# Scores of two attention heads issued in turn, chunk by chunk, on two row tiles with three rotating banks

## The chip, the cores and the metric

The kernel runs on one core of one Trainium2 chip. The metric is device time in microseconds (us) of one execution, as the median of several; lower is better.

## The reference, cut to what matters

The reference is a small hybrid block over `x` of shape (4, 512, 128): a causal softmax attention with 16 heads, a mixture-of-experts layer, a retention layer and the mixture-of-experts layer again. The change touches the softmax attention alone:

```python
Q = _normalize((x @ W_q.T).reshape(b, t, 16, 4));  K = _normalize(...)
Qn = _normalize(jnp.einsum('bthd,hde->bthe', Q, W_nudge))
scores = jnp.einsum('bqhd,bkhd->bhqk', Qn, K) * SCALE + k_bonus    # per key and head
scores = jnp.where(causal, -jnp.inf, scores)
attn = jax.nn.softmax(scores, axis=-1)
out = jnp.einsum('bhqk,bkhv->bqhv', attn, V).reshape(b, t, 16 * 64)
return out @ W_out.T
```

## The kernel before, in words

Each engine runs its own list of instructions, written out by hand; semaphores named in `S[...]` order the engines among each other. The softmax attention is a loop of 16 steps (`STEPS`), a step being one batch entry `b` and one group `g` of four heads. Within a step the heads form two pairs, p = 0 and p = 1.

**Scores.** `qkt` holds the turned queries and keys of the four heads of a step, in bf16, each head on 32 partitions of its own (rows 32g to 32g+31: three parts of each operand plus the bonus and the maximum). The 512 keys of a head make four blocks of 128; key block k only meets queries from 128k on, so the matmuls are 512, 384, 256 and 128 columns wide. They are put into three chunks, `CHUNKS`: key block 0 (512 columns), key blocks 1 and 3 (384 and 128), key block 2 (256). `scores(pe, te, s, g)` issues the three chunks of one head, chunk c into PSUM bank c (`SB[c]`), line 811. Ahead of each chunk it waits on `expd` until the exponentials of the same chunk of the head before have read that bank.

**Exponentials.** `attn_act` on ScalarE does one `activation` for each chunk (line 901), head after head, into `probs`. Ahead of a head it waits on `denned`, until the denominators of the step before that used the same part of `probs` are done.

**Masks and sums.** `attn_pool` on GpSimd zeroes the blocks on the diagonal with an `affine_select` for each chunk (line 933), increments `masked` once after the third one of a head, drains, and adds two key blocks of that head into `first_two` (line 938). VectorE adds the other two key blocks to that (`sums`, lines 972 and 975).

**Averages.** `average(pe, te, s, p, tiles)`, line 822, multiplies the exponentials with V for the key blocks in `tiles`; the two heads of a pair stand on two column tiles of 64 columns. It waits on `masked` for both heads of the pair, and on `normed` for its bank. `denominators` (line 834) multiplies ones with the sums, `project` (line 844) multiplies the normed output of a pair with the output weights, `turn` (line 799) turns the operands of the next step, and VectorE copies them to `qkt` (`operands`, line 989) once the last scores of the step have been issued. `norm` (lines 958 to 967) on VectorE turns and inverts the denominators and scales the output.

**Order on TensorE.** In a step: turn (s+1); average (s, pair 0, blocks 0 and 1); scores of head 2; average (blocks 2 and 3); scores of head 3; denominators of pair 0; project pair 1 of the step before; average (s, pair 1, blocks 0 and 1); scores of head 0 of step s+1; average (blocks 2 and 3); scores of head 1 of step s+1; denominators of pair 1; project pair 0.

**Routing between the heads.** From the second batch entry on, the routing of the mixture of experts of the batch entry before runs in the gaps: turns and scores on TensorE in the third step of a batch entry and counts in the fourth; statistics, normalising and the picking of experts on VectorE; gated rows on ScalarE; and, in steps 9 to 15, indirect DMAs issued by GpSimd (`scatter_pool`, line 464), two in each step, both in its second pair.

Of the kernel before, what the change touches and what calls it, by code (L numbers as in the profile page):

```python
# [6 lines left out]
def hybrid_block_kernel(nc: bass.Bass, x_in: bass.AP, w_qk: bass.AP, w_qk_rows: bass.AP, fold: bass.AP,  # L7
# [11 lines left out]
    P = 128  # L19
    B, T, D = x_in.shape  # L20
# [3 lines left out]
    HG = 4  # L24
    NG = H // HG
    assert NG >= 3
    STEPS = B * NG
# [4 lines left out]
    SLOT = 32  # L32
# [23 lines left out]
    with ctx:  # L56
# [69 lines left out]
        probs = sb("probs", [P, PB, SPAN])  # L126
# [327 lines left out]
        def scatter_pool(pool, f, q, pairs):  # L454

            if 0 in pairs:
                pool.wait_ge(S["routed"], sum(len(GROUPS[e]) for e in range(f)) + q + 1)
                pool.wait_ge(zeroed[f], 16)
            for i in pairs:
                t, k = i // 2 + GROUPS[f][q][0] * TT, i % 2  # L460
                c = k * NT + t
                if k == 0:
                    pool.wait_ge(S["rows_gated"], f * NT + t + 1)
                nc.gpsimd.indirect_dma_start(xg[f][:, :], bass.IndirectOffsetOnAxis(slots[:, c:c + 1], 0),  # L464
                                             rows_of[f][t // TT][:, k, t % TT, :], None)\
                    .then_inc(S["scattered"], 16)
# [333 lines left out]
                                        identb[:, :])  # L800
            last.then_inc(S["turned"], 1)

        def scores(pe, te, s, g):

            row = slice(SLOT * g, SLOT * (g + 1))
            if g == 0:
                pe.wait_ge(S["operands"], s + 1)
            for c in range(3):
                pe.wait_ge(S["expd"], 12 * s + 3 * g + c + 1)
                for k, off in CHUNKS[c]:  # L810
                    last = te.matmul(SB[c][:, off:off + T - k * P], qkt[row, 1, k * P:(k + 1) * P],  # L811
                                     qkt[row, 0, k * P:T], start=True, stop=True)
                last.then_inc(S["scored"], 1)

        def average(pe, te, s, p, tiles):

            if 0 in tiles:
                pe.wait_ge(S["masked"], HG * s + 2 * p + 2)
                pe.wait_ge(S["normed"], 2 * s + p + 1)
            for k in tiles:  # L820
                for i in range(2):
                    te.matmul(OB[p][DV * i:DV * (i + 1), k * P:T], Vs[:, s, k, 2 * p + i, :],  # L822
                              probs[:, 2 * p + i, BLK[k]:BLK[k] + T - k * P], start=(k == 0), stop=(k == TT - 1))
# [27 lines left out]
        def attn_pe(pe):  # L851
            te = nc.tensor
            pe.wait_ge(S["loads_late"], 7 * 16)
            turn(te, 0)
            keep_clock(1)
            scores(pe, te, 0, 0)
            scores(pe, te, 0, 1)
            for s in range(STEPS):
                b, g = s // NG, s % NG
                if s < STEPS - 1:  # L860
                    pe.wait_ge(S["operands"], s + 1)
                    if b > 0 and g == 3:
                        pe.wait_ge(S["sc_out"], b)
                    elif b > 1 and g == 0:
                        pe.wait_ge(S["cnt_out"], b - 1)
                    turn(te, s + 1)
                if s == 0:
                    keep_clock(2)
                average(pe, te, s, 0, (0, 1))
                scores(pe, te, s, 2)  # L870
                average(pe, te, s, 0, (2, 3))
                scores(pe, te, s, 3)
                denominators(pe, te, s, 0)
                if s > 0:
                    project(pe, te, s - 1, 1)
                average(pe, te, s, 1, (0, 1))
                if s < STEPS - 1:
                    scores(pe, te, s + 1, 0)
                if b > 0 and g == 2:
                    route_turn_pe(pe, 0, b - 1, TURN_A)  # L880
                average(pe, te, s, 1, (2, 3))
                if s < STEPS - 1:
                    scores(pe, te, s + 1, 1)
                if b > 0 and g == 2:
                    route_score_pe(pe, 0, b - 1, TURN_A)
                denominators(pe, te, s, 1)
                if b > 0 and g == 3:
                    route_count_pe(pe, 0, b - 1, TURN_A)
                project(pe, te, s, 0)
            project(pe, te, STEPS - 1, 1)  # L890

        def attn_act(act):
            se = nc.scalar
            act.sem_inc(S["expd"], 3)

            def exps(s, g, reuse=True):
                if reuse:
                    act.wait_ge(S["denned"], 2 * s + g // 2 - 1)
                for c in range(3):
                    act.wait_ge(S["scored"], 12 * s + 3 * g + c + 1)  # L900
                    se.activation(probs[:, g, 512 * c:512 * c + WIDTH[c]], SB[c][:, 0:WIDTH[c]],  # L901
                                  ACT.Exp).then_inc(S["expd"], 1)

            for s in range(STEPS):
                b, at = s // NG, s % NG
                for g in range(HG):
                    exps(s, g, s > 0)
                    if at == 3 and b > 0 and g == 0:
                        route_turned_act(act, 0, b - 1, TURN_A)
                    elif at == 3 and b > 0 and g == 1:  # L910
                        route_scored_act(act, 0, b - 1, TURN_A)
                    elif at == 0 and b > 1 and g == 1:
                        route_counted_act(act, 0, b - 2, TURN_A)
                        route_gates_act(act, 0, b - 2)
                    elif at == 0 and b > 1 and g > 1:
                        route_rows_act(act, 0, b - 2, (g - 2,))
                    elif at == 1 and b > 1 and g < 2:
                        route_rows_act(act, 0, b - 2, (2 + g,))
            route_counted_act(act, 0, B - 2, TURN_A)
            route_gates_act(act, 0, B - 2)  # L920

        def attn_pool(pool):
            ge = nc.gpsimd

            def mask(s, g):

                for c, at, n in ((0, BLK[0], 1), (1, BLK[1], 2), (2, BLK[2], 1)):
                    pool.wait_ge(S["expd"], 12 * s + 3 * g + c + 4)
# [7 lines left out]
                last.then_inc(S["masked"], 1)  # L936
                pool.drain()  # L937
                ge.tensor_tensor(first_two[:, g, :], probs[:, g, P:T], probs[:, g, BLK[1]:BLK[1] + T - P], ALU.add)\  # L938
                    .then_inc(S["summed"], 1)

            for s in range(STEPS):
                b, at = s // NG, s % NG
                for g in range(HG):
                    mask(s, g)
                    if b > 0 and at == 1 and g == 1:
                        route_power_pool(pool, 0, b - 1)
                    if b > 1 and at > 0 and g > 1:
                        scatter_pool(pool, 0, b - 2, (2 * (at - 1) + g - 2,))
                    elif b > 2 and at == 0 and g > 1:
                        scatter_pool(pool, 0, b - 3, (4 + g,))  # L950

        def attn_dve(dve):
            dve.sem_inc(S["normed"], 2)
# [1017 lines left out]
```

## Time and profile before

| | us |
|---|---|
| median of 3 runs | 691.39 |
| lowest and highest | 688.1, 698.26 |
| the profiled execution | 698.73 |
| its span, first to last instruction | 696.9 |

The profiled execution lies at the upper end of the timed runs. A busy share is a mean over the whole span; the softmax attention takes the stretch from about 99 to 328 us of it.

### The profile page before, as it was taken

The numbers are of one execution on the slowest core, as the hardware profiler recorded it, in microseconds if no ns is written. First come the engines' busy times: TensorE is split into PE (matmuls) and PEld (weight loads), VectorE is DVE, ScalarE is ACT, GpSimd is POOL, SyncE is SP. The second block draws the span as 40 slices with busy tenths as digits, with TensorE's granted clock in tenths as the row PEclk, the third lists the DMA queues.
The fourth block names the chain that finished last, engine by engine and source line by source line (L and its number), as shares of the span: only waits on it lengthen the run. The fifth ranks groups of instructions, "written<-read, shape, count | busy, mean of one in ns | idle before, by whom it ended". The sixth has DMA issues, their size and how long they took to land.

```text
span 696.9 us, 14039 instructions
## 1 busy us (share of the span) xinstructions
PE 579.2 (83%) x3882; PEld 370.9 (53%) x3883; DVE 415.8 (60%) x1244; ACT 294.1 (42%) x777; POOL 362.9 (52%) x567
## 2 busy tenths in 40 slices
PE   0788689999999889888859999988867979499990
PEld 0434234455544454445539889345435666398880
DVE  5478855667688757767545554365355675455543
ACT  1578424434535334432334555125424334155550
POOL 6377556556646765764543556322133466535560
PEclk9979899999999989998998999999879678989995
DMA  8999300000000000000012222400000001122226
GB/s 293 382 378 378 109 0 2 1 1 1 1 2 1 12 9 8 13 10 16 32 38 70 76 77 64 132 1 1 2 0 2 9 31 43 49 72 81 76 62 189
DMA packets 40359, 47.44 MB, mean 68 GB/s; under 512 B 4464, under 2 KB 27632, under 8 KB 40048
## 3 DMA queue, kind: packets, MB, share of 16 engines
q1 hardware_dynamic: 35696, 37.30, 16.4%
q0 software_dynamic: 4608, 9.48, 4.0%
q8 instruction: 26, 0.43, 0.3%
q14 instruction: 29, 0.24, 0.1%
HBM read 16.16 MB, written 30.60 MB: 67 GB/s over the span
## 4 chain that ended last, share of the span: by engine, by line
PE 55%; DVE 14%; POOL 7%; ACT 7%; issue 7%; DMA 3%; POOLq 3%; DVEq 2%; SPq 1%; ACTq 0%
PE bank L1275 12%; PE bank L822 9%; PE bank L1283 5%; ACT probs L901 4%; PE bank L811 4%; POOL slot_rows L464 3%; PE bank L1641 3%; PE bank L834 3%; PE bank L844 2%; PE bank L1267 2%; POOLq L937 2%; PE bank L498 2%; POOL probs L933 2%; PE bank L1083 2%; PE bank L1654 2%
## 5 line engine op out<-in xcount | busy, mean ns | idle before, releaser
L901 ACT ACTIVATE probs<-bank 128x512 f32<-128x512 f32 (+1 forms) x192 | 87.1, 529 | 130.0 <-PE bank L811 128.1
L1196 POOL DMA_INDIRECT results<-big,homes x80 | 76.6, 958 | 77.2 <-ACT big L1338 76.3
L1275 PE MATMUL bank<-big,probs 128*128 128x128 f32 x640 | 94.6, 293 | 1.4
L933 POOL TENSOR_SCALAR_AFFINE_SELECT probs<-probs 128x128 f32<-128x128 f32 (+1 forms) x192 | 60.5, 339 | 65.8 <-ACT probs L901 65.3
L822 PE MATMUL bank<-probs,big 128*64 128x256 f32 (+3 forms) x512 | 85.2, 455 | 10.9 <-POOL probs L933 10.8
L1275 PEld LDWEIGHTS bank<-big,probs 128*128 128x128 f32 x640 | 81.7, 200 | 10.4 <-issue 5.5
L938 POOL TENSOR_TENSOR first_two<-probs 128x384 f32<-128x384 f32 x64 | 64.0, 1000 | 18.9 <-issue 15.1
L1330 ACT ACTIVATE big<-bank 128x256 f32<-128x256 f32 x80 | 30.7, 383 | 68.8 <-PE bank L1275 68.8
L822 PEld LDWEIGHTS bank<-probs,big 128*64 128x64 f32 x512 | 31.7, 138 | 46.6 <-issue 25.5
L1357 DVE COPY homes<-big 128x1 int32 (+1 forms) x80 | 12.3, 154 | 69.3 <-PE bank L1267 69.3
L1572 POOL TENSOR_SCALAR_AFFINE_SELECT big<-big 128x512 f32<-128x512 f32 x32 | 20.0, 647 | 60.4 <-ACT big L1760 60.4
L1283 PE MATMUL bank<-wfo,big 128*128 x320 | 48.7, 276 | 0.4 <-DVE big L1363 0.4
L811 PE MATMUL bank<-qkt 32*128 32x512 bf16 (+3 forms) x256 | 46.5, 298 | 0.5 <-ACT probs L901 0.4
L844 PEld LDWEIGHTS bank<-wo,ot 128*128 128x128 f32 x256 | 32.6, 200 | 18.6 <-issue 17.9
L1283 PEld LDWEIGHTS bank<-wfo,big 128*128 128x128 f32 x320 | 42.1, 192 | 0.7 <-issue 0.7
L958 DVE STREAM_TRANSPOSE o<-bank 128x512 f32<-128x512 f32 x32 | 22.9, 716 | 31.0 <-PE bank L834 30.7
L811 PEld LDWEIGHTS bank<-qkt 32*128 32x128 bf16 x256 | 19.8, 92 | 39.0 <-issue 23.4
L464 POOL DMA_INDIRECT slot_rows<-big,slots x32 | 32.4, 1011 | 14.5 <-ACT big L444 7.4
L844 PE MATMUL bank<-wo,ot 128*128 128x128 f32 x256 | 38.8, 297 | 0.5 <-DVE ot L967 0.5
L474 PE MATMUL bank<-wv,cst 128*128 128x512 f32 x84 | 38.5, 596 | 0.0
L464 POOL DMA_INDIRECT slot_rows<-qks,slots x32 | 30.9, 967 | 14.0 <-issue 8.6
L1363 DVE TENSOR_TENSOR big<-big,bank 128x256 f32<-128x256 f32 x80 | 32.8, 411 | 3.1 <-ACT big L1330 3.1
(239 smaller groups left out, 1131.8 us busy)
## 6 DMA issues: line engine op xcount, KB each, us to landing
slot_rows<-blank SPq DMA_DIRECT2D x2, 9804.0 KB, 44.1
big<-slot_rows SPq DMA_DIRECT2D x80, 64.5 KB
qks<-results SPq DMA_DIRECT2D x16, 256.0 KB, 4.5
wff<-in_ffn_in SPq DMA_DIRECT2D x1, 2304.0 KB, 13.2
results<-big,homes POOLq DMA_INDIRECT x80
wfo<-in_ffn_out SPq DMA_DIRECT2D x1, 1152.0 KB, 11.8
x<-in_x_in SPq DMA_DIRECT2D x4, 256.0 KB, 3.8
out<-x SPq DMA_DIRECT2D x4, 256.0 KB, 2.7
```

Of the source, the lines that this page charges most:

```text
L464: nc.gpsimd.indirect_dma_start(xg[f][:, :], bass.IndirectOffsetOnAxis(slots[:, c:c + 1], 0), rows_of[f][t // TT][:, k, t % TT, :], None)\
L474: nc.tensor.matmul(bank[7][:, :], ident, wv[:, 0:512], start=True, stop=True)
L811: last = te.matmul(SB[c][:, off:off + T - k * P], qkt[row, 1, k * P:(k + 1) * P], qkt[row, 0, k * P:T], start=True, stop=True)
L822: te.matmul(OB[p][DV * i:DV * (i + 1), k * P:T], Vs[:, s, k, 2 * p + i, :], probs[:, 2 * p + i, BLK[k]:BLK[k] + T - k * P], start=(k == 0) ...
L844: last = te.matmul(PJB[:, t * P:(t + 1) * P], ot[:, p, t * P:(t + 1) * P], wo[:, 2 * g + p, :], start=(g == 0 and p == 0 and t == 0), stop ...
L901: se.activation(probs[:, g, 512 * c:512 * c + WIDTH[c]], SB[c][:, 0:WIDTH[c]], ACT.Exp).then_inc(S["expd"], 1)
L933: last = ge.affine_select(out=blk, in_=blk, compare_op=ALU.is_ge, fill=0.0, base=0, pattern=[[0, n], [1, P]] if n > 1 else [[1, P]], chann ...
L938: ge.tensor_tensor(first_two[:, g, :], probs[:, g, P:T], probs[:, g, BLK[1]:BLK[1] + T - P], ALU.add)\
L1196: nc.gpsimd.indirect_dma_start(yg[f][:, :], bass.IndirectOffsetOnAxis(homes[:, j:j + 1], 0), ys[:, j % NB, :], None).then_inc(stored_y[j % ...
L1275: last = te.matmul(MID[k][:, c * P:(c + 1) * P], wst[:, k, c * P:(c + 1) * P], xT[:, k, :], start=True, stop=True)
L1283: last = te.matmul(OUTB[k % 2][:, 0:D], hid[:, k, c * P:(c + 1) * P], wfo[:, w, c, :], start=(c == 0), stop=(c == 1))
L1363: ve.tensor_tensor(hid[:, k, :], act_in[:, k, :], MID[k][:, FF:2 * FF], ALU.mult)\
```

## The change

TensorE issues the scores of the two heads of a pair in turn. `scores` takes a pair p and a chunk c: for each key block of the chunk it issues a matmul of head 2p and one of head 2p+1, which stand on different rows of the array. The three banks rotate: chunk c of head i of the pair goes to bank (2c+i) % 3, so that the two matmuls write to different banks. Ahead of a chunk both banks must have been read. The six chunks of a pair stand in the order chunk 0 of both heads, chunk 1 of both, chunk 2 of both, and exponentials and masks follow in that order. On TensorE the three chunks of the next pair are now put between the parts of the average of the pair before: scores chunk 0, average block 0, scores chunk 1, average block 1, scores chunk 2, average blocks 2 and 3, denominators. `masked` is incremented by the masks of chunks 1 and 2 of each head; blocks 0 and 1 of an average wait for the masks of chunk 1 of both heads, blocks 2 and 3 for all. GpSimd does the six masks of a pair, one drain, and then the two additions. Its indirect DMAs come one after each pair instead of two in the second pair. ScalarE's work for the routing moves to the places between chunks 1 and 2 of a pair and behind chunk 2.

```diff
-        def scores(pe, te, s, g):
-            row = slice(SLOT * g, SLOT * (g + 1))
-            if g == 0:
+        def scores(pe, te, s, p, c):
+            if p == 0 and c == 0:
                 pe.wait_ge(S["operands"], s + 1)
-            for c in range(3):
-                pe.wait_ge(S["expd"], 12 * s + 3 * g + c + 1)
-                for k, off in CHUNKS[c]:
-                    last = te.matmul(SB[c][:, off:off + T - k * P], qkt[row, 1, k * P:(k + 1) * P],
+            pe.wait_ge(S["expd"], 12 * s + 6 * p + 2 * c + 2)
+            for n, (k, off) in enumerate(CHUNKS[c]):
+                for i in range(2):
+                    row = slice(SLOT * (2 * p + i), SLOT * (2 * p + i + 1))
+                    last = te.matmul(SB[(2 * c + i) % 3][:, off:off + T - k * P], qkt[row, 1, k * P:(k + 1) * P],
                                      qkt[row, 0, k * P:T], start=True, stop=True)
-                last.then_inc(S["scored"], 1)
+                    if n == len(CHUNKS[c]) - 1:
+                        last.then_inc(S["scored"], 1)
 
         def average(pe, te, s, p, tiles):
+            pe.wait_ge(S["masked"], 2 * HG * s + 4 * p + (4 if 2 in tiles else 2))
             if 0 in tiles:
-                pe.wait_ge(S["masked"], HG * s + 2 * p + 2)
                 pe.wait_ge(S["normed"], 2 * s + p + 1)
...
-                average(pe, te, s, 0, (0, 1))
-                scores(pe, te, s, 2)
+                scores(pe, te, s, 1, 0)
+                average(pe, te, s, 0, (0,))
+                scores(pe, te, s, 1, 1)
+                average(pe, te, s, 0, (1,))
+                scores(pe, te, s, 1, 2)
                 average(pe, te, s, 0, (2, 3))
-                scores(pe, te, s, 3)
                 denominators(pe, te, s, 0)
...
+            def exps(s, p, c):
+                if s > 0 and c == 0:
+                    act.wait_ge(S["denned"], 2 * s + p - 1)
+                for i in range(2):
+                    act.wait_ge(S["scored"], 12 * s + 6 * p + 2 * c + i + 1)
+                    se.activation(probs[:, 2 * p + i, 512 * c:512 * c + WIDTH[c]], SB[(2 * c + i) % 3][:, 0:WIDTH[c]],
                                   ACT.Exp).then_inc(S["expd"], 1)
...
-                for g in range(HG):
-                    mask(s, g)
+                for p in range(2):
+                    for c in range(3):
+                        mask(s, p, c)
+                    pool.drain()
+                    add_two(s, 2 * p)
+                    add_two(s, 2 * p + 1)
...
-                    if b > 1 and at > 0 and g > 1:
-                        scatter_pool(pool, 0, b - 2, (2 * (at - 1) + g - 2,))
+                    if b > 1 and at > 0:
+                        scatter_pool(pool, 0, b - 2, (2 * (at - 1) + p,))
```

The second pair of a step is treated in the same way, with the scores of pair 0 of step s+1.

## Rows read from the trace of the kernel before

**Rows 1.** The page: busy time by engine; granted TensorE clock in 40 slices.
```profile
PE 579.2 (83%) x3882; PEld 370.9 (53%) x3883; DVE 415.8 (60%) x1244; ACT 294.1 (42%) x777; POOL 362.9 (52%) x567
...
PEclk9979899999999989998998999999879678989995
```

**Rows 2.** Windows of the attention (stretch, its length, each engine's busy time); first and last average.
```profile
130.00:187.00 57.00, 56.11 (x402) 29.11 (x399) 40.91 (x95) 24.87 (x55) 35.22 (x73) 1.00 0.00 1
...
L822 PE MATMUL bank<-probs,big x512: 272/458/1116, 103.9 to 324.9; 128*64 128x512 f32 x43, 128*64 128x256 f32 x43, 128*64 128x128 f32 x43, 128*64 128x384 f32 x42
```

**Rows 3.** Timeline of TensorE (start us, length us), one half step and a turn.
```profile
147.22 1.73 PE L822 MATMUL bank<-probs,big 128*64 128x512 f32 x8 [0.18 <-POOL probs L933]
...
148.88 0.71 PE L811 MATMUL bank<-qkt 32*128 32x512 bf16 x4
...
150.33 0.73 PE L811 MATMUL bank<-qkt 32*128 32x512 bf16 x4
...
150.99 0.44 PE L834 MATMUL bank<-probs,ones 128*64 128x128 f32 x4
...
152.00 1.16 PE L844 MATMUL bank<-wo,ot 128*128 128x128 f32 x8
...
153.00 0.61 PE L799 MATMUL bank<-identb,qks 128*128 128x128 bf16 x8
...
153.54 1.72 PE L822 MATMUL bank<-probs,big 128*64 128x512 f32 x8
```

**Rows 4.** Timeline of TensorE in narrow windows: average, four score matmuls, average.
```profile
148.46 0.49 PE L822 MATMUL bank<-probs,big 128*64 128x384 f32 x2
...
148.88 0.39 PE L811 MATMUL bank<-qkt 32*128 32x512 bf16 x1
...
149.33 0.27 PE L811 MATMUL bank<-qkt 32*128 32x256 bf16 x1
...
149.52 0.44 PE L822 MATMUL bank<-probs,big 128*64 128x256 f32 x2
```

**Rows 5.** Timeline of TensorE in the retention layer: four row tiles, four banks.
```profile
497.49 1.14 PE L1641 MATMUL bank<-big 32*128 32x512 f32 x8
498.56 1.16 PE L1628 MATMUL bank<-rqkv,xnT 128*128 128x128 f32 x8
```

**Rows 6.** Timeline of ScalarE, GpSimd and VectorE, the same half step.
```profile
149.36 2.81 ACT L901 ACTIVATE probs<-bank 128x512 f32<-128x512 f32 x6 [3.31 <-PE bank L811]
...
150.13 0.29 POOL L933 TENSOR_SCALAR_AFFINE_SELECT probs<-probs 128x128 f32<-128x128 f32 x1 [1.79 <-ACT probs L901]
...
152.12 0.72 DVE L958 STREAM_TRANSPOSE o<-bank 128x512 f32<-128x512 f32 x1 [1.92 <-PE bank L834]
152.37 0.90 POOL L933 TENSOR_SCALAR_AFFINE_SELECT probs<-probs 128x128 f32<-128x128 f32 x3
...
154.83 0.42 DVE L972 TENSOR_TENSOR first_two<-first_two,probs 128x256 f32<-128x256 f32 x1
...
156.03 0.29 DVE L975 TENSOR_TENSOR first_two<-first_two,probs 128x128 f32<-128x128 f32 x1
```

**Rows 7.** Waits in the attention (total us, times, longest); an indirect DMA on GpSimd.
```profile
PE bank L822 <- POOL probs L933: 10.8, 15, 1.6
...
PE bank L834 <- DVE first_two L975: 6.1, 4, 1.8
...
226.66 1.22 POOL L464 DMA_INDIRECT slot_rows<-big,slots  x1 [0.19 <-issue]
```

**Rows 8.** Timeline: an addition and a sum at once; denominators after a wait for VectorE.
```profile
276.76 0.99 POOL L938 TENSOR_TENSOR first_two<-probs 128x384 f32<-128x384 f32 x1 [0.77 <-issue]
276.82 1.08 DVE L975 TENSOR_TENSOR first_two<-first_two,probs 128x128 f32<-128x128 f32 x1
...
256.20 0.69 PE L834 MATMUL bank<-probs,ones 128*64 128x128 f32 x4 [1.83 <-DVE first_two L975]
...
258.10 2.08 PE L844 MATMUL bank<-wo,ot 128*128 128x128 f32 x8
```

More of the change, by code:

```diff
@@ L855, in attn_pe @@
             keep_clock(1)
-            scores(pe, te, 0, 0)
-            scores(pe, te, 0, 1)
+            for c in range(3):
+                scores(pe, te, 0, 0, c)
             for s in range(STEPS):
@@ L875, in attn_pe @@
                     project(pe, te, s - 1, 1)
-                average(pe, te, s, 1, (0, 1))
                 if s < STEPS - 1:
-                    scores(pe, te, s + 1, 0)
+                    scores(pe, te, s + 1, 0, 0)
+                average(pe, te, s, 1, (0,))
+                if s < STEPS - 1:
+                    scores(pe, te, s + 1, 0, 1)
                 if b > 0 and g == 2:
                     route_turn_pe(pe, 0, b - 1, TURN_A)
+                average(pe, te, s, 1, (1,))
+                if s < STEPS - 1:
+                    scores(pe, te, s + 1, 0, 2)
                 average(pe, te, s, 1, (2, 3))
-                if s < STEPS - 1:
-                    scores(pe, te, s + 1, 1)
                 if b > 0 and g == 2:
@@ L894, in attn_act @@
             act.sem_inc(S["expd"], 3)
[L896 to L901, printed above, removed]
+            def exps(s, p, c):
[4 more added lines that the diff above has]
+                    se.activation(probs[:, 2 * p + i, 512 * c:512 * c + WIDTH[c]], SB[(2 * c + i) % 3][:, 0:WIDTH[c]],
                                   ACT.Exp).then_inc(S["expd"], 1)
@@ L905, in attn_act @@
                 b, at = s // NG, s % NG
-                for g in range(HG):
-                    exps(s, g, s > 0)
-                    if at == 3 and b > 0 and g == 0:
+                for p in range(2):
+                    exps(s, p, 0)
+                    exps(s, p, 1)
+                    if at == 3 and b > 0 and p == 0:
                         route_turned_act(act, 0, b - 1, TURN_A)
-                    elif at == 3 and b > 0 and g == 1:
+                    elif at == 0 and b > 1 and p == 1:
+                        route_rows_act(act, 0, b - 2, (0,))
+                    elif at == 1 and b > 1 and p == 0:
+                        route_rows_act(act, 0, b - 2, (2,))
+                    exps(s, p, 2)
+                    if at == 3 and b > 0 and p == 0:
                         route_scored_act(act, 0, b - 1, TURN_A)
-                    elif at == 0 and b > 1 and g == 1:
+                    elif at == 0 and b > 1 and p == 0:
                         route_counted_act(act, 0, b - 2, TURN_A)
                         route_gates_act(act, 0, b - 2)
[L915 to L918, printed above, removed]
+                    elif at == 0 and b > 1 and p == 1:
+                        route_rows_act(act, 0, b - 2, (1,))
+                    elif at == 1 and b > 1 and p == 0:
+                        route_rows_act(act, 0, b - 2, (3,))
             route_counted_act(act, 0, B - 2, TURN_A)
@@ L923, in attn_pool, with mask @@
             ge = nc.gpsimd
-            def mask(s, g):
-                for c, at, n in ((0, BLK[0], 1), (1, BLK[1], 2), (2, BLK[2], 1)):
-                    pool.wait_ge(S["expd"], 12 * s + 3 * g + c + 4)
+            def mask(s, p, c):
+                at, n = ((BLK[0], 1), (BLK[1], 2), (BLK[2], 1))[c]
+                for i in range(2):
+                    g = 2 * p + i
+                    pool.wait_ge(S["expd"], 12 * s + 6 * p + 2 * c + i + 4)
                     pool.sem_inc(S["seen"], 1)
@@ L935, in mask, with add_two @@
                                             channel_multiplier=-1)
-                last.then_inc(S["masked"], 1)
-                pool.drain()
+                    if c > 0:
+                        last.then_inc(S["masked"], 1)
+            def add_two(s, g):
                 ge.tensor_tensor(first_two[:, g, :], probs[:, g, P:T], probs[:, g, BLK[1]:BLK[1] + T - P], ALU.add)\
@@ L942, in attn_pool @@
                 b, at = s // NG, s % NG
-                for g in range(HG):
-                    mask(s, g)
-                    if b > 0 and at == 1 and g == 1:
+                for p in range(2):
+                    for c in range(3):
+                        mask(s, p, c)
+                    pool.drain()
+                    add_two(s, 2 * p)
+                    add_two(s, 2 * p + 1)
+                    if b > 0 and at == 1 and p == 0:
                         route_power_pool(pool, 0, b - 1)
-                    if b > 1 and at > 0 and g > 1:
-                        scatter_pool(pool, 0, b - 2, (2 * (at - 1) + g - 2,))
-                    elif b > 2 and at == 0 and g > 1:
-                        scatter_pool(pool, 0, b - 3, (4 + g,))
+                    if b > 1 and at > 0:
+                        scatter_pool(pool, 0, b - 2, (2 * (at - 1) + p,))
+                    elif b > 2 and at == 0:
+                        scatter_pool(pool, 0, b - 3, (6 + p,))
         def attn_dve(dve):
```

## The prediction

> **What bounds the kernel now.** I read the page first: TensorE is busy 83% of the span and no other engine over 60% [rows 1]. The change touches one stage, so the second view is the windows of that stage. In 57 us of plain attention steps TensorE is busy 56.11 us, VectorE 40.91, GpSimd 35.22, ScalarE 24.87 [rows 2]: there, what TensorE issues sets the time. The third view is its timeline [rows 3]; starts count, since ends are modelled. In one half step: average of blocks 0 and 1 from 147.22 to 148.88 (1.66), scores 0.64, average of blocks 2 and 3 from 149.52 to 150.33 (0.81), scores 0.66, denominators 1.01, projection 1.00, turn 0.54 (once in a step). Two halves make 6.32 + 5.78 = 12.1; with the projection slightly longer ahead of a wait and a wait of some 0.2 for masks, a plain step takes about 12.4. From the first to the last average it is 221 us [rows 2]; the rest over 16 plain steps is routing work, waits and stretches at half clock. The waits view has 10.8 us of TensorE before averages, released by GpSimd's masks, and 6.1 us before denominators, released by VectorE's sums [rows 7].
>
> **The matmuls.** A head's scores are 1280 columns. The first three matmuls (1024 columns) take 149.33 − 148.88 = 0.45, which is 2.3 columns per ns: a matmul costs its columns at 2.4 GHz and some 10 ns. The last (256 columns, 0.107) is followed by an average 0.19 later: 0.08 for leaving. For entering: the last pair of 384-column matmuls of the average (two 64-column tiles at once, 384 columns of one of two passes, 2/2.4 ns each, 0.32) starts at 148.46, the scores at 148.88: 0.10 [rows 4]. Nothing in the scores overlaps today, since all four matmuls of a head stand on the same rows.
>
> **Do two row tiles overlap?** The scores have no row for it, the retention layer has. There, four f32 matmuls on four row tiles into four banks (8 records of 512 columns, 0.427 each at the average's rate of two cycles) are all issued within 498.56 − 497.49 = 1.07; in turn they would take 3.4, fully overlapped 0.85 [rows 5]. So overlap is real here, with about 0.2 over for switching and stagger. I take it as full for two heads in bf16. The bounds: no overlap (0 saved) and full overlap.
>
> **Sum for TensorE.** Per half: two visits of 0.56 with 0.10 in and 0.08 out cost 1.12 + 0.16 + 0.20 = 1.48; the entry to the first average was there too and now leads to scores. After: visits of 0.22 + 0.01, 0.215 + 0.02 and 0.107 + 0.01, together 0.58, three exits 0.24, and two entries 0.20 (the third is the old one): 1.02. The denominators follow an average with the same tiles, at no switch. Saved: 0.46 per half, 14.7 in 32 halves; without overlap it is a loss of 0.1 per half.
>
> The Trainium skill says in "TensorEngine Tiling (Array Packing)", Key Properties, that changing the tiling mode drains the engine, which speaks against three visits in place of two. If a switch waited for the whole record of the last score matmul, it would be 0.27 − 0.107 = 0.16 rather than 0.08, and 32 added visits would cost 2.6 us more. The rows have 0.08 to 0.10, whatever was in flight, and the sum goes by them.
>
> **The added waits.** A chunk waits for both its banks, so for the first exponential of the chunk before. From the start of a chunk to that exponential it is 0.48 (148.88 to 149.36) [rows 4, 6], an exponential of 512 is about 0.6 long, plus some 0.06: 1.14 until the next chunk may start. Between chunk 0 and chunk 1 stand 0.31 of visit, 0.91 of average block 0 and 0.10: 1.32, covered. Between chunk 1 and chunk 2: 0.32 + 0.66 + 0.10 = 1.08, so 0.05 of wait per half. What is queued behind it is average 2 and 3 and everything after. 0.05 × 32 = 1.6 us: TensorE's net is 13.1.
>
> **Masks.** Scores of a pair are now all issued before the last part of the previous average, a denominators, a projection and (every second time) a turn. Its chunk 1 masks come about 3.5 after chunk 0, and the average that needs them 5.7 after: nearly 2 us of slack where there was none. The 10.8 us of waits go. But GpSimd then nears its own limit where it issues DMAs: a head costs it 152.37 − 150.13 = 2.24 [rows 6], a pair 4.5, and an indirect DMA 1.22 with 0.15 ahead [rows 7]: 5.85 per half, against 5.7 for TensorE. In the 14 halves of steps 9 to 15 that gives back 0.2 each, 2.8: 8.0 remain. That the DMAs are one per pair is what makes the halves even; their data has long been ready.
>
> **Sums and VectorE.** The two additions of a pair now follow each other, so the second head's sum ends about 3.9 after chunk 1's mask rather than 2. It is needed by the denominators; these come more than 5 after the masks, so this is hidden by the earlier exponentials. VectorE's own loop is: denominators end, norm 154.83 − 152.12 = 2.71, two sums 156.03 + 0.29 − 154.83 = 1.49 [rows 6], denominators 1.01 and some 0.2 of signals: 5.4 per half, with 0.7 for the operands every second half lying beside the denominators. Under 5.7, by only 0.3. In steps with picking, counting and statistics (7, 11 and 15 and the ones after) VectorE is already late [rows 7], and what TensorE saves there turns into wait: I take 8 halves at 0.42, 3.4. An addition and a sum at the same time cost: the sum of 0.29 took 1.08 beside an addition of GpSimd [rows 8]. In plain halves norm lies beside the additions and the sums after them, so I take nothing for it in the sum; one collision in each half (0.7) would bring the loop to 6.1.
>
> **Sum.** 13.1 + 8.0 − 3.4 = 17.7 us, to 681.0 for the profiled execution. That one lies 7.3 above the median; two stretches at half clock in the attention (256.2 on [rows 8], and again near the end) explain such an excess, and I leave them out of the gain. Against the median: 691.4 − 17.7 = 673.7.
>
> **Rivals.** (1) *Two row tiles do not overlap* in bf16, or weight loads stand between: the heads cost what they did, the added visit 0.1 to 0.15 per half (−4), the mask waits still go (8.0, and VectorE takes less): 687. Against it stands the retention layer. (2) *VectorE becomes the bound everywhere*: the loop of 5.4 grows by sums beside masks and additions to 6.0. Then halves shrink by only 0.2 from 6.2, 6.4 in all, plus part of the mask waits: 681. For it: 1.08 against 0.29, and a slack of 0.3. (3) *Slower: the clock.* After the 1.83 wait for VectorE the projection took 2.08 instead of 1.16, and the clock stayed at half for some 6.6 us [rows 8], which costs 3.3. Pairs also halve the columns that pass. If TensorE falls to half clock after the waits in ten of the 16 steps, 33 us go, and the kernel is at 707; six such stretches cancel the gain. For it: longer waits in the VectorE-bound steps. Against it: plain steps have next to no wait, and TensorE stays issued nearly without gap. (4) *More gain*: GpSimd and VectorE keep up in the late steps and one of the half-clock stretches goes: 664.
>
> **How the numbers follow.** The forecast has 0.58, rival 1 0.12, rival 2 0.15, rival 3 0.08, rival 4 0.07. The range takes in rivals 1, 2 and 4: 664 to 687. About 2% (13.8 us, 677.6) is what a measurement of this kernel can tell from no change; the forecast lies beyond it by 4, so some of its chance falls within: faster 0.57, same 0.34, slower 0.09.
>
> **What would show it.** Score matmuls of two heads starting within 0.03 of each other, and visits of about 0.31, 0.32 and 0.20: overlap. Plain steps of 11.4 to 11.5 instead of 12.4. The 10.8 of waits for masks close to zero; in steps 9 to 15 GpSimd without idle time. Waits of scores for exponentials of 0.05. Sums of VectorE done just before the denominators; if waits for L975 grow from 6.1 to over 15, rival 2 is right. It is wrong altogether if the clock in the attention's slices falls below 0.9, or if visits last as long as the columns of both heads.

## The result, and the profile after

Over 20 runs each the kernel before has a median of 694.25 us and the changed one 684.77 us; the ratio, taken over the fast runs alone, is 0.9866, with an interval from 0.9841 to 0.9892. By that ratio it is 9.3 us less, where 17.7 were forecast: a gain clear of zero, but under the 2% that the prediction asks for before it calls a kernel faster. Two later measurements of the same kernel gave 0.9756 (0.9675 to 0.9836), whose interval does not meet the first, and 0.9823 (0.9783 to 0.9863). So a ratio moves by about 1% from one measurement to the next. The profiled execution took 682.83 us, against 698.73 before.

The page of the changed kernel: busy time by engine, the granted clock, and the chain that ended last, by engine. TensorE's busy share stayed at 83% of a shorter span, VectorE's rose from 60% to 63% [rows 1], and VectorE now holds 26% of the chain. The last line is the chain of the kernel before, where it held 14%.

```profile
PE 564.7 (83%) x3882; PEld 357.6 (53%) x3883; DVE 426.1 (63%) x1244; ACT 296.1 (43%) x777; POOL 370.1 (54%) x567
...
PEclk9989898999989899997989999999979578899995
...
PE 49%; DVE 26%; issue 7%; POOL 5%; DVEq 4%; DMA 3%; ACT 2%; POOLq 1%; SPq 1%; ACTq 0%
```

```profile
PE 55%; DVE 14%; POOL 7%; ACT 7%; issue 7%; DMA 3%; POOLq 3%; DVEq 2%; SPq 1%; ACTq 0%
```

The timeline of TensorE over one half step and to the end of the next (start, length), answering to [rows 3]:

```profile
118.13 1.08 PE L823 MATMUL bank<-probs,big 128*64 128x512 f32 x4
...
119.14 0.39 PE L811 MATMUL bank<-qkt 32*128 32x384 bf16 x4
...
119.46 0.87 PE L823 MATMUL bank<-probs,big 128*64 128x384 f32 x4
...
120.26 0.28 PE L811 MATMUL bank<-qkt 32*128 32x256 bf16 x2
...
120.47 0.87 PE L823 MATMUL bank<-probs,big 128*64 128x256 f32 x8
...
121.17 0.39 PE L835 MATMUL bank<-probs,ones 128*64 128x128 f32 x4
...
122.13 1.16 PE L845 MATMUL bank<-wo,ot 128*128 128x128 f32 x8
...
123.22 0.39 PE L811 MATMUL bank<-qkt 32*128 32x512 bf16 x2
...
123.54 1.08 PE L823 MATMUL bank<-probs,big 128*64 128x512 f32 x4
...
129.41 1.08 PE L823 MATMUL bank<-probs,big 128*64 128x512 f32 x4
```

The visits to the scores last 0.32, 0.32 and 0.21 from their first start to the next average's, 0.85 for two heads, where two heads took 1.30. From average to average the half without a turn takes 123.54 − 118.13 = 5.41, and the half with a turn 129.41 − 123.54 = 5.87. The half with a turn took 153.54 − 147.22 = 6.32 before [rows 3]: 0.45 less. A plain step took 12.4 from turn to turn before and takes 11.28 or 11.64 now. Narrow windows show the pair itself: four matmuls, of 384 columns twice and 128 twice, with the first two both shown at 119.14 and the last two at 119.31 and 119.32.

```profile
119.14 0.34 PE L811 MATMUL bank<-qkt 32*128 32x384 bf16 x2
...
119.31 0.22 PE L811 MATMUL bank<-qkt 32*128 32x128 bf16 x2
119.32 0.21 PE L811 MATMUL bank<-qkt 32*128 32x128 bf16 x1
```

TensorE's longest waits in the attention, answering to [rows 7] (total us, times, longest). The 10.8 us for masks are gone entirely [rows 7]; the 6.1 us for VectorE's sums have become 14.4:

```profile
PE bank L835 <- DVE first_two L995: 14.4, 12, 2.2
...
PE bank L811 <- ACT probs L907: 1.4, 2, 0.7
...
PE bank L845 <- DVE ot L987: 1.0, 1, 1.0
```

One such wait, on the timeline of all engines in a step with routing (step 7). VectorE comes from norm, spends 190.93 to 192.68 on the picking of experts, reaches the first sum only at 192.68, and its last sum takes 0.95 beside GpSimd's two additions. TensorE waits 2.03 for it, and then issues the projection over 2.06 instead of 1.16: half clock.

```profile
190.93 0.19 DVE L303 TENSOR_REDUCE top<-sc 128x4 f32<-128x32 f32 x1
...
192.31 0.87 PE L823 MATMUL bank<-probs,big 128*64 128x256 f32 x8
192.31 0.30 DVE L315 SCALAR_TENSOR_TENSOR sc<-pick,sc 128x32 f32<-128x32 f32 x1
192.68 0.65 DVE L992 TENSOR_TENSOR first_two<-first_two,probs 128x256 f32<-128x256 f32 x1
...
193.61 0.51 DVE L992 TENSOR_TENSOR first_two<-first_two,probs 128x256 f32<-128x256 f32 x1
194.01 2.00 POOL L954 TENSOR_TENSOR first_two<-probs 128x384 f32<-128x384 f32 x2 [0.16 <-issue]
194.20 0.95 DVE L995 TENSOR_TENSOR first_two<-first_two,probs 128x128 f32<-128x128 f32 x1
...
195.21 0.52 PE L835 MATMUL bank<-probs,ones 128*64 128x128 f32 x4 [2.03 <-DVE first_two L995]
...
196.94 2.06 PE L845 MATMUL bank<-wo,ot 128*128 128x128 f32 x8
```

In plain steps, too, the sums meet the masks of GpSimd. Here the second pair's first sums take 0.56 and 0.62 instead of 0.42, and the weight load of the denominators waits 0.38 for VectorE; this is one of the steps of 11.64:

```profile
136.25 0.56 DVE L992 TENSOR_TENSOR first_two<-first_two,probs 128x256 f32<-128x256 f32 x1
...
137.03 1.50 POOL L947 TENSOR_SCALAR_AFFINE_SELECT probs<-probs 128x256 f32<-128x256 f32 x4 [0.49 <-ACT probs L907]
137.09 0.62 DVE L992 TENSOR_TENSOR first_two<-first_two,probs 128x256 f32<-128x256 f32 x1
...
138.18 0.20 PEld L835 LDWEIGHTS bank<-probs,ones 128*64 128x64 f32 x4 [0.38 <-DVE first_two L995]
```

I call the stretch from the first average to the start of the last denominators *the stage*. The windows of the stage, before and after (stretch, length, busy time of PE, PEld, DVE, ACT, POOL, then clock and DMA):

```profile
103.90:325.50 221.60, 203.98 (x1420) 108.01 (x1422) 152.91 (x363) 91.56 (x214) 140.33 (x268) 0.97 0.02 6
```

```profile
106.70:314.00 207.30, 192.45 (x1422) 96.37 (x1420) 158.76 (x359) 93.41 (x214) 146.63 (x267) 0.97 0.02 6
```

It is 14.3 us shorter. TensorE's busy time is 11.5 us less, and the time in which it is not busy 2.8 less (17.6 and 14.8): the 10.8 of waits for masks went, and 8.3 more of waits for sums came. VectorE, with nearly the same instructions, is busy 5.9 us more, and GpSimd 6.3.

Two things outside the stage. At its start the very first scores now wait for two exponentials (0.69 each), and in this execution the four filler records after them ran at half clock:

```profile
100.09 0.39 PE L811 MATMUL bank<-qkt 32*128 32x512 bf16 x2
...
102.91 3.37 PE L474 MATMUL bank<-wv,cst 128*128 128x512 f32 x4
...
106.74 1.08 PE L823 MATMUL bank<-probs,big 128*64 128x512 f32 x4
```

From the first scores to the first average it is 6.65 us, against 4.6 before. And the retention layer, which the change doesn't touch, ran from 457.5 to 548.4 before (90.9 us), from 446.3 to 532.6 after (86.3), and from 445.9 to 536.8 (90.9) in another profile of the same changed kernel. So a pair of profiles can differ by 4.6 us there for nothing that the kernels do.

```profile
L1661 PE MATMUL bank<-big x128: 587/692/1217, 446.3 to 532.6; 32*128 32x512 f32 x128
```

```profile
L1661 PE MATMUL bank<-big x128: 587/692/1218, 445.9 to 536.8; 32*128 32x512 f32 x128
```

### The profile page after: what moved, and what is told of

Its sections match the earlier page's. It is cut to its first block, busy times and chain, and to the rows that moved or that the text cites. A ratio compares the mean times of both kernels' runs of the same rounds, so it can differ in the third digit from the quotient of the medians.

```text
span 681.1 us, 13977 instructions
## 1 busy us (share of the span) xinstructions
PE 564.7 (83%) x3882; PEld 357.6 (53%) x3883; DVE 426.1 (63%) x1244; ACT 296.1 (43%) x777; POOL 370.1 (54%) x567
## 4 chain that ended last, share of the span: by engine, by line
PE 49%; DVE 26%; issue 7%; POOL 5%; DVEq 4%; DMA 3%; ACT 2%; POOLq 1%; SPq 1%; ACTq 0%
PE bank L1295 13%; PE bank L1303 5%; PE bank L823 5%; PE bank L835 4%; POOL slot_rows L464 3%; PE bank L1661 3%; PE bank L845 2%; DVE first_two L995 2%; DVE o L982 2%; DVE ot L987 2%; PE bank L1287 2%; PE bank L811 2%; DVE o L978 2%; PE bank L1103 2%; PE bank L1674 1%
## 5 line engine op out<-in xcount | busy, mean ns | idle before, releaser
L907 ACT ACTIVATE probs<-bank 128x512 f32<-128x512 f32 (+1 forms) x192 | 88.6, 524 | 111.7 <-PE bank L811 111.6
L947 POOL TENSOR_SCALAR_AFFINE_SELECT probs<-probs 128x128 f32<-128x128 f32 (+1 forms) x192 | 68.4, 373 | 58.0 <-ACT probs L907 56.0
L823 PE MATMUL bank<-probs,big 128*64 128x256 f32 (+3 forms) x512 | 90.3, 454 | 0.0
L845 PEld LDWEIGHTS bank<-wo,ot 128*128 128x128 f32 x256 | 34.7, 211 | 19.5 <-issue 18.3
L845 PE MATMUL bank<-wo,ot 128*128 128x128 f32 x256 | 41.1, 309 | 1.0 <-DVE ot L987 1.0
L823 PEld LDWEIGHTS bank<-probs,big 128*64 128x64 f32 x512 | 28.5, 136 | 23.5 <-issue 15.1
L474 PE MATMUL bank<-wv,cst 128*128 128x512 f32 x84 | 40.0, 615 | 0.0
L464 POOL DMA_INDIRECT slot_rows<-big,slots x32 | 31.4, 981 | 14.8 <-ACT big L444 7.7
L978 DVE STREAM_TRANSPOSE o<-bank 128x512 f32<-128x512 f32 x32 | 22.9, 715 | 26.0 <-PE bank L835 25.8
L992 DVE TENSOR_TENSOR first_two<-first_two,probs 128x256 f32<-128x256 f32 x64 | 33.2, 519 | 7.7 <-POOL first_two L954 5.0
L811 PEld LDWEIGHTS bank<-qkt 32*128 32x128 bf16 x256 | 9.6, 91 | 52.3 <-ACT probs L907 46.0
L811 PE MATMUL bank<-qkt 32*128 32x512 bf16 (+3 forms) x256 | 34.3, 305 | 1.4 <-ACT probs L907 1.4
```

The source lines that it names most:

```text
L474: nc.tensor.matmul(bank[7][:, :], ident, wv[:, 0:512], start=True, stop=True)
L811: last = te.matmul(SB[(2 * c + i) % 3][:, off:off + T - k * P], qkt[row, 1, k * P:(k + 1) * P], qkt[row, 0, k * P:T], start=True, stop=True)
L845: last = te.matmul(PJB[:, t * P:(t + 1) * P], ot[:, p, t * P:(t + 1) * P], wo[:, 2 * g + p, :], start=(g == 0 and p == 0 and t == 0), stop ...
L907: se.activation(probs[:, 2 * p + i, 512 * c:512 * c + WIDTH[c]], SB[(2 * c + i) % 3][:, 0:WIDTH[c]], ACT.Exp).then_inc(S["expd"], 1)
L978: ve.transpose(turned_den, DNB[:, :]).then_inc(S["den_used"], 1)
```

## The experiments

My theory after the result (T1): matmuls and masks brought what was forecast, and VectorE took a large part back, because it was already close to the bound. The rivals: the overlap of row tiles brings nothing (T2); the clock takes the gain back (T3). Kernels measured beside each other share their runs of the kernel before. Stage lengths are from one profile each.

**The changed kernel again**, twice, beside the other runs.

> The changed kernel itself, for the chip of the other runs. Theory T1 (the matmuls and the masks brought what was forecast, 12 and 11 us of the attention, and waits for VectorE's sums ahead of the denominators took 8 back): 0.985 to 0.989 of before, with 13 to 16 us of TensorE waiting for L995 in the trace, and no wait before averages for masks. Rival T2 (the gain is from the masks alone, the overlap brings nothing): the same. Rival T3 (the clock takes it back): more stretches at half clock in the attention than before, which differ from run to run.

Measured: 681.25 us, 0.9756, faster than the 0.985 to 0.989 that I expected; stage 105.6 to 311.9, waits for sums 13.5.

> The changed kernel once more, beside the next three. T1: from the first average to the last denominators 206 to 208 us, where the kernel before has 221.6; 0.983 to 0.988 of before.

Measured: 683.11 us, 0.9823; stage 107.5 to 315.2, waits for sums 15.2. The waits are stable at 13.5 to 15.2, as T1 has it. The stretches at half clock are not stable. Cut into windows of 1 us, the stage of the first profile has four of them (from 195, 229, 253 and 308), that of the first repetition three (from 203, 251 and 305; none after the wait of 2.04 at 193.8), that of the second two (from 205 and 253), and that of a variant further down, which moves GpSimd's additions, one (from 306). The windows of the last three stages:

```profile
105.60:311.90 206.30, 190.69 (x1422) 95.49 (x1420) 160.12 (x361) 93.39 (x214) 148.06 (x268) 0.98 0.02 6
```

```profile
107.50:315.20 207.70, 189.96 (x1422) 94.34 (x1420) 160.41 (x359) 93.41 (x214) 147.11 (x267) 0.98 0.02 6
```

```profile
104.60:311.60 207.00, 188.06 (x1422) 93.57 (x1420) 163.21 (x363) 93.34 (x214) 148.51 (x268) 0.99 0.02 6
```

| stretches at half clock | TensorE busy | not busy | stage, us |
|---|---|---|---|
| 4 | 192.5 | 14.8 | 207.3 |
| 3 | 190.7 | 15.6 | 206.3 |
| 2 | 190.0 | 17.7 | 207.7 |
| 1 (variant) | 188.1 | 18.9 | 207.0 |

With fewer stretches at half clock TensorE is busy for less time and waits for that much longer, and the stage keeps its length. So T3 falls: the clock does not take the gain back.

**Same rows: no overlap.**

```diff
-                    row = slice(SLOT * (2 * p + i), SLOT * (2 * p + i + 1))
+                    row = slice(SLOT * 2 * p, SLOT * (2 * p + 1))
```

> The changed kernel with both heads of a pair computed from the rows of the first head, so that no two score matmuls stand on different row tiles (the second head's scores are the first's, so the output is another). T1: each half of a step gets 0.53 us of matmul columns more, 17 us in all, of which the waits for sums swallow 5 to 8: 9 to 12 us above the changed kernel, so about level with the kernel before. T2: within 3 us of the changed kernel.

Measured: 688.09 us, 0.9886 (0.9815 to 0.9958), where the changed kernel beside it had 0.9756: 6.8 us slower by the medians. The visits are 0.54, 0.54 and 0.31 instead of 0.32, 0.32 and 0.21, so 0.54 more per half, 17 us in all, and the waits for sums fell to 6.5.

```profile
118.93 0.61 PE L811 MATMUL bank<-qkt 32*128 32x384 bf16 x4
119.47 0.87 PE L823 MATMUL bank<-probs,big 128*64 128x384 f32 x4
```

The two lines are one visit on the timeline. TensorE's waits in the same profile (total, times, longest):

```profile
PE bank L835 <- DVE first_two L995: 6.5, 7, 2.0
```

T2 falls: two row tiles overlap, and it is worth 17 us of TensorE. But less than half of it reaches the end, somewhat less than the 9 to 12 that I had expected, since 8 us stand in waits for VectorE instead.

**One sum less, in both kernels.**

```diff
-                ve.tensor_tensor(first_two[:, g, P:3 * P], first_two[:, g, P:3 * P],
-                                 probs[:, g, BLK[2]:BLK[2] + 2 * P], ALU.add)
-                ve.drain()
```

> The changed kernel without the first of VectorE's two sums of each head (L992, left out, so the denominators lack two blocks). That takes about 0.52 us from VectorE for each head, 33 us in all. T1: the waits before denominators fall from 14 us to under 4, and the kernel is 10 to 14 us faster than the changed one. T3 (clock, not VectorE): the waits shrink but the time moves by less than 5 us.

> The kernel before without the same first sum (left out, so the denominators lack two blocks). T1: VectorE was late only in four places there, 6 us: 3 to 6 us faster than before. If the same step brings as much here as in the changed kernel (10 us or more), VectorE's sums bounded both kernels alike, and T1 is wrong in saying that the change made them the bound.

Measured: the changed kernel 662.79 us, 0.9492 (0.9425 to 0.956), the kernel before 684.67 us, 0.9815 (0.9733 to 0.9898). Both are more than expected. Their stages:

```profile
105.40:316.30 210.90, 198.06 (x1421) 105.17 (x1422) 118.54 (x296) 91.56 (x214) 136.50 (x266) 1.00 0.02 5
```

```profile
108.00:293.10 185.10, 183.65 (x1422) 92.86 (x1420) 124.17 (x295) 93.40 (x214) 139.19 (x267) 1.00 0.02 6
```

| stage, us | before | changed | gain |
|---|---|---|---|
| with both sums | 221.6 | 207.3 | 14.3 |
| with one sum | 210.9 | 185.1 | 25.8 |

This is the verdict on the change. With VectorE relieved it brings 25.8 us in the stage, and TensorE is busy for 183.65 of 185.10 us. VectorE takes 11.5 of them back. By the medians of the same four kernels, measured beside each other, the change brings 13.2 us with both sums (694.40 to 681.25) and 21.9 with one, so VectorE takes 8.7. The windows also give the matmuls their price, since both stages run at a clock of 1.00: TensorE's busy time falls by 198.06 − 183.65 = 14.4 us, 0.45 for each of 32 halves. The rest, 11.4, is time in which it was not busy, nearly all of it waits for masks.

The starts of the turns on TensorE's timeline (115.73, 165.42 and 296.11 before; 117.27, 163.12 and 287.59 in the changed kernel; 117.26, 166.95, 290.76 and 117.60, 162.71, 270.84 with one sum) tell where VectorE takes its part:

| us | before | changed | before, one sum | changed, one sum |
|---|---|---|---|---|
| four plain steps | 49.7 | 45.9 | 49.7 | 45.1 |
| the next nine, with the routing | 130.7 | 124.5 | 123.8 | 108.1 |

In plain steps the first sum costs the changed kernel 0.7 us in all; in the nine steps with the routing it costs 16.3, where the kernel before pays 6.9. There the change brings 6.2 us instead of 15.7.

T1 was wrong in one point: I expected 3 to 6 us in the kernel before and got 9.7. VectorE's lateness already cost 10.7 us of its stage, more than its 6.1 us of waits show. TensorE's busy time fell by 5.9 us as well: both stretches at half clock stood behind such waits [rows 8], and here the clock is 1.00.

**The fourth key block on TensorE.** VectorE's second sum goes; the denominators take that block as a further matmul.

```diff
-            for n in range(2):
+            for n in range(3):
...
-                    at, src = ((0, probs[:, g, 0:P]), (P, first_two[:, g, :]))[n]
+                    at, src = ((0, probs[:, g, 0:P]), (P, first_two[:, g, :]),
+                               (3 * P, probs[:, g, BLK[3]:BLK[3] + P]))[n]
...
-                                 probs[:, g, BLK[2]:BLK[2] + 2 * P], ALU.add)
-                ve.drain()
-                ve.tensor_tensor(first_two[:, g, 2 * P:3 * P], first_two[:, g, 2 * P:3 * P],
-                                 probs[:, g, BLK[3]:BLK[3] + P], ALU.add).then_inc(S["all_summed"], 1)
+                                 probs[:, g, BLK[2]:BLK[2] + 2 * P], ALU.add).then_inc(S["all_summed"], 1)
```

> The changed kernel with the second of VectorE's two sums of a head (L995) gone: TensorE takes that block straight into the denominators, with one more matmul of 128 columns for each head. VectorE loses 0.37 us per head, 24 us in all; TensorE gets 0.23 per half, 7 us. T1 (VectorE's work bounds the steps with routing, the plain ones are TensorE's): waits before denominators from 14 to under 6 us, net 3 to 8 us faster than the changed kernel. T3 (clock): no more than the clock's own spread, or slower by TensorE's 7 us.

Measured: 675.2 us, 0.9682 (0.9595 to 0.9769), stage 106.7 to 300.1, so 13 to 14 us shorter than the changed kernel's, and waits for sums of 2.7. That is more than the 3 to 8 us that I expected. TensorE does more and the kernel is faster: VectorE was the bound.

```profile
PE bank L836 <- DVE first_two L993: 2.7, 5, 0.9
```

**The copy on ScalarE.**

```diff
+                    if p == 1 and s < STEPS - 1:
+                        act.wait_ge(S["turned"], s + 2)
+                        se.activation(qkt[:, :, :].rearrange("p k t -> p (k t)"), TB, ACT.Copy)\
+                            .then_inc(S["operands"], 1)
...
-                if s < STEPS - 1:
-                    operands(s + 1)
```

> The changed kernel with the copy of the turned operands (L1009, 0.69 us in each step) done by ScalarE, which is idle more than half of the time, behind the exponentials of the step's last scores. VectorE loses 11 us in all, and the copy lies ahead of norm in its order. T1: 3 to 6 us faster than the changed kernel, with the waits before denominators at 6 to 10 us. If it is hidden (the copy lies beside the denominators even in steps where VectorE is late): under 1 us.

Measured: 682.91 us, 0.984 (0.9784 to 0.9895), stage 105.1 to 311.8, waits for sums 15.1. No gain, where I had expected 3 to 6 us: the 11 us of copies lie between the sums and norm, while TensorE does the denominators, which norm waits for anyway. Here, busy time of the bounding engine counts only where it stands in the loop denominators, norm, sums, denominators.

**The indirect DMAs behind the second pair again.**

```diff
-                    if b > 1 and at > 0:
-                        scatter_pool(pool, 0, b - 2, (2 * (at - 1) + p,))
+                    if b > 1 and at > 0 and p == 1:
+                        scatter_pool(pool, 0, b - 2, (2 * (at - 1), 2 * (at - 1) + 1))
...
```

> The changed kernel with both indirect DMAs of a step behind the second pair again, as in the kernel before. T1: the masks now have some 2 us of slack, so even two DMAs (2.7 us) in a half bring a wait for masks of under 1 us in each of 7 steps: 0 to 4 us slower than the changed kernel. If the even spread of the DMAs was what removed the 10.8 us of waits for masks, 7 us slower or more, with waits of averages for L947 back in the trace.

Measured: 678.58 us, 0.9778 (0.9717 to 0.9839), stage 104.2 to 307.4, with no wait of TensorE for masks and 10.8 of waits for sums. So the even spread is not what removed the waits for masks; what is left is the slack of the new order. If anything the spread costs: the stage is 3 to 4 us shorter without it. The medians, taken beside different runs of the kernel before, do not separate that from nothing.

**The additions apart.**

```diff
-            def mask(s, p, c):
+            def mask(s, p, c, heads=(0, 1)):
...
-                for i in range(2):
+                for i in heads:
...
-                    for c in range(3):
-                        mask(s, p, c)
-                    pool.drain()
-                    add_two(s, 2 * p)
-                    add_two(s, 2 * p + 1)
+                    mask(s, p, 0)
+                    mask(s, p, 1)
+                    for i in range(2):
+                        mask(s, p, 2, (i,))
+                        pool.drain()
+                        add_two(s, 2 * p + i)
```

> The changed kernel with the addition of a head's first two blocks right behind that head's last mask (mask of chunk 2, drain, addition, then the same for the second head), instead of both additions at the end. The first head's sum is ready 0.4 us sooner, the second's 0.2 later. T1 (it is the amount of VectorE's work that counts, not when the additions come): within 2 us of the changed kernel. Rival (the pair of additions collides with VectorE's sums): 3 us faster or more, and L992 back from 0.52 to 0.44 us on the mean.

Measured: 684.37 us, 0.9864 (0.9793 to 0.9935), stage 104.6 to 311.6, waits for sums 16.8, and the first sum still at 0.50. Moving the additions brings nothing, and the rival falls. That the first sum grew from 0.44 to 0.52 stays true (5.1 us over 64, all in all):

```profile
L972 DVE TENSOR_TENSOR first_two<-first_two,probs 128x256 f32<-128x256 f32 x64 | 28.1, 439 | 9.5 <-POOL first_two L938 6.8
```

```profile
L992 DVE TENSOR_TENSOR first_two<-first_two,probs 128x256 f32<-128x256 f32 x64 | 33.2, 519 | 7.7 <-POOL first_two L954 5.0
```

**The fillers at the start.**

```diff
             for c in range(3):
+                if c > 0:
+                    keep_clock(1)
                 scores(pe, te, 0, 0, c)
...
-                if s == 0:
-                    keep_clock(2)
```

> The changed kernel with one filler matmul (keep_clock) ahead of chunk 1 and of chunk 2 of the very first scores, and the two fillers ahead of the first average gone. In the changed kernel TensorE waits twice for an exponential there (1.4 us in sum), and the fillers after it ran at half clock in one profile. If the start is what the forecast missed: first scores to first average from 5.0 to 6.7 us down to under 4, and 1 to 3 us faster than the changed kernel; if not, within 1 us.

Measured: 683.85 us, 0.9837 (0.9785 to 0.9888), level with the 0.9823 of the changed kernel beside it. First scores to first average is 3.8 us, as wanted, but the stage became 209.5 us long and waits for sums 16.0: what the start gives, the next wait for VectorE takes. The first denominators, at 109.07, now wait 0.79 for VectorE, which they did not do in the changed kernel.

**The projection ahead of the denominators.**

```diff
-                denominators(pe, te, s, 0)
                 if s > 0:
                     project(pe, te, s - 1, 1)
+                denominators(pe, te, s, 0)
```

> The changed kernel with the projection of the pair before ahead of the first pair's denominators instead of behind them. It fills 1.0 us of TensorE's wait for VectorE where there is one. T1: TensorE's waits at the first pair's denominators shrink by about 1 us each (4 to 6 us of the 14), but VectorE's own loop is as long as before where it is late, so 0 to 3 us faster. T3 (waits of 2 us bring half clock, and that is what costs): the stretches at half clock go too, and 5 us or more.

Measured: 689.18 us, 0.993 (0.9898 to 0.9963): slower than the changed kernel, against what I expected. The denominators start 1 us later where there was no wait, norm and the sums follow, and in plain steps a wait of 1 us appears in a half that had at most 0.4. A plain step takes 12.62 instead of 11.28 or 11.64:

```profile
126.85 0.44 PE L835 MATMUL bank<-probs,ones 128*64 128x128 f32 x4 [0.98 <-DVE first_two L995]
...
139.47 0.44 PE L835 MATMUL bank<-probs,ones 128*64 128x128 f32 x4 [0.97 <-DVE first_two L995]
```

Its stage runs from 105.7 to 318.7 with waits for sums of 17.1, and has two stretches at half clock (from 207 and 262), where the changed kernel's first profile has four: it is longer all the same. That speaks against T3 once more, and the loop through VectorE is shown to have next to no slack even in plain steps.

**Combined.** The fourth key block on TensorE, the DMAs behind the second pair, and the fillers.

> The changed kernel with what helped: the fourth key block taken by TensorE in the denominators instead of VectorE's second sum, both indirect DMAs behind the second pair, and the fillers at the start. T1: first average to last denominators 189 to 193 us, and 0.955 to 0.968 of the kernel before, 3 to 8 us ahead of the version with the fourth key block alone at the most. If the three overlap (each relieves the same wait): no better than that version's 0.968.

Measured: 666.05 us, 0.9594 (0.9558 to 0.9631), stage 104.4 to 297.9, waits for sums 2.8. It beats both kernels, by 17 us the changed one beside it. Nearly all of that is the fourth key block's: its stage is 193.4 alone and 193.5 here, so the other two add nothing in the stage. The medians do not settle it, as the 0.9682 of the fourth key block alone has an interval that reaches down to 0.9595.

## Why the prediction was wrong

**What held.** The measured time lies within the range, and the direction was right. Two row tiles overlap, as the retention layer's rows had it [rows 5]: pairs start within 0.01. The half with a turn became 0.45 shorter, where the working has 0.46 before the added waits; plain steps take 11.46 on the mean, where it has 11.4 to 11.5. The Trainium skill's page "TensorEngine Tiling (Array Packing)", Key Properties, has a drain at each change of tiling. The trace shows little beyond the columns: 0.32 for 0.213 of columns, 0.11 at each visit. The waits for masks vanish.

**The step that failed** is the one on VectorE: "I take 8 halves at 0.42, 3.4". It measured 8.3 in waits alone, 14.4 instead of 6.1, and 11.5 of the stage by the table with one sum. The term was sized by how many halves I thought late and by TensorE's saving in each. But the prediction itself had VectorE's loop at 5.4 per half, and the changed half without a turn is 5.41. That is no slack, and so extra work of VectorE ahead of a sum, such as the 1.75 of picking in step 7, comes out as a wait. The place was right, the steps with the routing; the size was not.

A second step failed with it: "In plain halves ... I take nothing for it". The sums do meet the masks: L992 and L995 grew by 5.6 us in all, and two of the four plain steps are 0.35 longer, 0.7 us together. How the rest of the growth divides between the late steps is not shown.

**The rivals.** Rival 2, with 0.15, named the right engine and came nearer with its 681. But it had VectorE bounding every half, with 0.2 gained in each of 32. The plain steps gained 1.14 or 0.78, so they are mostly TensorE's still, and its mark (waits of over 15) was not met by 14.4; the repetitions have 13.5 and 15.2. Of rival 3 one sign came: the page shows an 8 or a 7 for the clock in four slices that touch the attention, where it was two before [rows 1]. By itself it says nothing, as the stage's mean is 0.97 both times, and the four profiles above show that more of these stretches do not make it longer.

**Luck in the sum.** The 17.7 lies only 3.4 above the stage's 14.3 because two misses stand against each other. With VectorE relieved the stage gains 25.8: 14.4 of matmuls, where the net term is 13.1 (the 0.05 of wait for exponentials in each half did not come), and 11.4 around the masks, where the term is 8.0 (the 2.8 kept for GpSimd did not come either). Those two terms were 4.7 too small, and the term for VectorE was 8.1 too small.

**What stays open.** Between 14.3 of the stage and 9.3 of the ratio some 5 us are not settled. The start, for which no term stood, took 2.0 us more in the profile; the experiment on it says that VectorE's next wait absorbs such time. The spread of the measurements is as wide as the gap (0.9756 to 0.9866 for one kernel), and the retention layer alone takes 86 or 91 us from one execution to the next. And the stage before, 221.6, is from a single profile whose execution lies 4.5 us above the median of 20; if the two stretches at half clock that it holds are missing in most executions, 14.3 is too much. No run here decides that.

## What to carry to other kernels

When a change shortens the bounding engine's loop, write down the loop of the next engine with the same care, and compare the two for each kind of step and not on the mean: here the second loop had 0.3 us of slack by my own working, a step brought it 1.75 us of other work, and 11.5 of 25.8 us went there. Take a piece of the suspected engine's work away in both kernels; the four numbers show at once what the change is worth and what the other engine takes. Work moved off an engine helps only where it stands in the loop: the copy of 0.69 brought nothing, the sum of 0.37 brought 13 to 14 us in the stage.

## What was unexpected of the hardware

A wait of 2 us on TensorE was followed by half clock in some places and not in others of the same kernel: in one profile of the changed kernel after the waits of 2.03 and 1.95, in another not after one of 2.04 at the same place. In the changed kernel these stretches did not lengthen the stage: it is 206.3 to 207.7 us long with two, three or four of them, and 207.0 with one in the variant with the additions apart. A sum of 128 × 128 on VectorE takes 0.29 us at the least and 0.95 beside an addition of GpSimd.
